# The last iterations of an attention stage in an order of their own on each engine

## The diff under test

Iteration 16 stays in the old form; iterations 17 to 21 are written out for each engine. On VectorE the second probe moves from before group 15's residual to behind its normalisation, and `search_h_near` from before the maxima of groups 13 and 14 to behind them. The transposed absolute values of groups 13 and 15 go to bank XT, which held x's transposes, while the others stay in `abs_ps`. On GpSimd the power for group 13's norm no longer stands behind the copy of candidates, and `ternary(1)`, which makes the second weight, moves to the end. On TensorE 22 products of 256 columns whose results nobody reads are put between the transposes (`keep_clock`).

```diff
--- before.py
+++ after.py
@@ -284,7 +284,7 @@
         def over_batches(t, n):
             return t[:, :].unsqueeze(1).to_broadcast([P, G, n])
 
-        def pipeline(eng, step_fn):
+        def pipeline(eng, step_fn, drain):
 
 
             first = DEPTH + 2 + DEPTH % 2
@@ -293,8 +293,12 @@
             with eng.Fori(first, NG - 1, 2) as i:
                 for k in range(2):
                     step_fn(i + k, k)
-            for i in range(NG, NG + DEPTH):
-                step_fn(i, i % 2)
+            step_fn(NG, NG % 2)
+            drain()
+
+        def abs_bank(g):
+
+            return XT if isinstance(g, int) and g in (NG - 3, NG - 1) else abs_ps
 
         def runs(g):
 
@@ -468,7 +472,6 @@
             def phase_a(i, r):
                 if runs(i):
                     x_variance(i, r)
-                if runs(i) or runs(i - H_NORM):
                     scales_of(i, r)
                 if isinstance(i, int) and i == 0:
                     value_bias()
@@ -484,9 +487,11 @@
                 if isinstance(i, int) and i == 7:
                     ternary_above(1)
                 if isinstance(i, int) and i == NG:
-                    ternary(1)
+                    scales_of(NG, r)
                 if runs(i - ATTEND):
                     h_variance(i - ATTEND, (r + ATTEND) % 2)
+                if isinstance(i, int) and i == NG:
+                    scales_of(NG + 1, 1 - r)
                 if runs(i - LARGEST):
                     keep_candidates(i - LARGEST, (r + LARGEST) % 2)
                 if isinstance(i, int) and i == 2:
@@ -494,7 +499,18 @@
                     pool.tensor_scalar(g_col[:, :], g_in, G_SCALE, 0.0, ALU.mult, ALU.add).then_inc(g_ready, 1)
                     search_tables()
 
-            pipeline(pool, phase_a)
+            def drain():
+
+                h_variance(NG - 2, 0)
+                scales_of(NG + 2, 0)
+                keep_candidates(NG - 5, 1)
+                h_variance(NG - 1, 1)
+                scales_of(NG + 3, 1)
+                for g in range(NG - 4, NG - 1):
+                    keep_candidates(g, g % 2)
+                ternary(1)
+
+            pipeline(pool, phase_a, drain)
 
 
             def scale(c, r):
@@ -602,8 +618,17 @@
                     if runs(i - lag):
                         stage(i - lag, (r + lag) % 2)
 
+            def drain():
+                exps(NG - 1, 1)
+                hT_affine(NG - 4, 0)
+                pT_copy(NG - 1, 1)
+                absolute(NG - 4, 0)
+                for g in range(NG - 3, NG):
+                    hT_affine(g, g % 2)
+                    absolute(g, g % 2)
+
             weights()
-            pipeline(act, phase_a)
+            pipeline(act, phase_a, drain)
 
             def phase_b(c):
                 for n in range(KB * c, KB * (c + 1)):
@@ -709,10 +734,11 @@
             def largest(g, r):
                 wait_apart(dve, cand1_ready, g - 1, dve_went_on)
                 wait_apart(dve, abs_full, g + 1, dve_went_on)
+                values = abs_bank(g)
                 is_last = isinstance(g, int) and g == NG - 1
                 dst = cand1[:, g * G * TOP:(g + 1) * G * TOP] if is_last else top_1[r]
                 for j in range(G):
-                    last = dve.max(dst[:, j * TOP:(j + 1) * TOP], abs_ps[:, j * T:(j + 1) * T])
+                    last = dve.max(dst[:, j * TOP:(j + 1) * TOP], values[:, j * T:(j + 1) * T])
                 last.then_inc(cand1_ready if is_last else top1_ready, 1)
 
             def weight_sums():
@@ -900,14 +926,31 @@
                         dve.wait_ge(tables, 11)
                         dve.wait_ge(cand1_ready, PROBED1[0])
                         first_probe(Q1, step1, 0, cand1, PROBED1[0], rank_h)
-                    if i == NG + 1 and stage is largest:
-                        dve.wait_ge(cand1_ready, PROBED1[1])
-                        second_probe(Q1, step1, 0, cand1, PROBED1[1], rank_h, MARGIN1)
-                    if i == NG + 3 and stage is h_norm:
-                        search_h_near(Q1, step1)
+
+            def drain():
+
+                largest_score(NG - 1, 1)
+                invert_sums(NG - 2, 0)
+                centre(NG - 1, 1)
+                residual(NG - 2, 0)
+                h_moments(NG - 2, 0)
+                h_norm(NG - 3, 1)
+                largest(NG - 5, 1)
+                invert_sums(NG - 1, 1)
+                residual(NG - 1, 1)
+                h_moments(NG - 1, 1)
+                h_norm(NG - 2, 0)
+                largest(NG - 4, 0)
+                h_norm(NG - 1, 1)
+                dve.wait_ge(cand1_ready, PROBED1[1])
+                second_probe(Q1, step1, 0, cand1, PROBED1[1], rank_h, MARGIN1)
+                largest(NG - 3, 1)
+                largest(NG - 2, 0)
+                search_h_near(Q1, step1)
+                largest(NG - 1, 1)
 
             rank_h, step1 = order_statistics(TOK * E)[0], Chain(dve, Q1["step"])
-            pipeline(dve, phase_a)
+            pipeline(dve, phase_a, drain)
 
             def slow_search(s, data, n_all):
 
@@ -1200,9 +1243,14 @@
                 pe.wait_ge(abs_ready, g + 1)
                 if isinstance(g, int) and g == 0:
                     pe.wait_ge(gamma_ready, 1)
-                wait(pe, top1_ready, g)
+                if isinstance(g, int) and g == NG - 3:
+                    pe.wait_ge(xT_out, NG)
+                elif isinstance(g, int) and g > NG - 3:
+                    pe.wait_ge(top1_ready, g - 1)
+                else:
+                    wait(pe, top1_ready, g)
                 for j in range(G):
-                    last = pe.transpose(abs_ps[:, j * T:(j + 1) * T], hT_abs[r][:, j * T:(j + 1) * T], ident[:, :])
+                    last = pe.transpose(abs_bank(g)[:, j * T:(j + 1) * T], hT_abs[r][:, j * T:(j + 1) * T], ident[:, :])
                 last.then_inc(abs_full, 1)
 
             def k_project(g, r):
@@ -1241,6 +1289,11 @@
                     last = pe.matmul(o_ps[:, j // 2, j % 2, :], pT[r][:, j * T:(j + 1) * T], v_sb[r][:, j, :], start=True, stop=True)
                 last.then_inc(o_full, 1)
 
+            def keep_clock(unused, n):
+
+                for _ in range(n):
+                    pe.matmul(unused[:, 0:2 * P], ones_bf[:, :], w12T[:, 0:2 * P], start=True, stop=True)
+
             def total(s, ready, n, columns, values, summed):
 
                 pe.wait_ge(s[ready], n)
@@ -1266,16 +1319,35 @@
                                    (p_transpose, SOFTMAX), (abs_transpose, LARGEST), (score, PROJECT)):
                     if runs(i - lag):
                         stage(i - lag, (r + lag) % 2)
-                    if stage is h_transpose and isinstance(i, int) and i == NG + 2:
-                        probe_total(Q1, 1)
 
                 if isinstance(i, int) and i == 2:
                     weight_totals()
-                if isinstance(i, int) and i == NG + 1:
-                    pe.wait_ge(centred, NG)
-                    probe_total(Q1, 0)
-
-            pipeline(pe, phase_a)
+
+            def drain():
+
+                attend(NG - 2, 0)
+                h_transpose(NG - 4, 0)
+                p_transpose(NG - 1, 1)
+                abs_transpose(NG - 5, 1)
+                pe.wait_ge(centred, NG)
+                probe_total(Q1, 0)
+                attend(NG - 1, 1)
+                h_transpose(NG - 3, 1)
+                pe.wait_ge(v_out, NG)
+                pe.wait_ge(w_quant, 1)
+                abs_transpose(NG - 4, 0)
+                abs_transpose(NG - 3, 1)
+                keep_clock(VV, 4)
+                h_transpose(NG - 2, 0)
+                keep_clock(VV, 6)
+                h_transpose(NG - 1, 1)
+                abs_transpose(NG - 2, 0)
+                probe_total(Q1, 1)
+                keep_clock(VV, 4)
+                abs_transpose(NG - 1, 1)
+                keep_clock(VV, 8)
+
+            pipeline(pe, phase_a, drain)
 
             def search_h_sums(s):
                 pe.wait_ge(s["above_counted"], 2)
```

## What the kernel has to compute

```python
# x: 64 batches x 128 tokens x 128 features; ctx: 64 x 77 x 128
x = x + attention(layernorm(x), ctx, ctx, mask)      # softmax(q k^T / sqrt(128)) v
h = layernorm(x) * ln_g + ln_b
# amax = 99.5% quantile of |h| over ALL elements, s = 127 / amax
h = clip(round(h * s), -128, 127) / s
z = gelu(h @ ternary(w1).T)
# the same again: a quantile of |z| over ALL elements, then
out = x + quantised(z) @ ternary(w2).T
```

## Where the time went without the edit

| | before |
|---|---|
| median of 3 runs | 218.5 us (218.21 to 219.0) |
| profiled execution, its own time | 219.38 us |
| its span in the trace | 217.6 us |
| VectorE busy | 190.3 us (87%) |
| TensorE busy | 165.7 us (76%) |
| ScalarE busy | 151.2 us (69%) |
| GpSimd busy | 86.4 us (40%) |

### One profiled run, no edit

One profiled execution on the slowest core, in us unless ns is written; L12 is line 12 of the kernel. 1 busy time (PEld: TensorE's weight loads), 2 busy tenths in 40 slices (PEclk: granted clock), 3 DMA queues, 4 the chain that ended last, 5 costly groups with the idle time before them and its releaser, 6 DMA issues. The chain is left out here.

```text
span 217.6 us, 4638 instructions
## 1 busy us (share of the span) xinstructions
PE 165.7 (76%) x1261; PEld 125.8 (58%) x1261; DVE 190.3 (87%) x706; ACT 151.2 (69%) x265; POOL 86.4 (40%) x167
## 2 busy tenths in 40 slices
PE   8999999999999999745334497677656593367883
PEld 8889999999999999733233132222213131157663
DVE  1379999999999999997587799999999879699994
ACT  2878899999999999524300188888865260499991
POOL 4568968644444445222000125555544200064420
PEclk9999999999999999975555569999999678558999
DMA  4853232322222100000000000000000000005776
GB/s 134 254 153 86 80 82 77 80 77 79 77 77 78 32 25 3 0 2 0 0 0 2 0 0 2 3 0 0 0 2 0 3 0 2 2 0 165 210 205 194
DMA packets 20319, 11.88 MB, mean 55 GB/s; under 512 B 1165, under 2 KB 20046, under 8 KB 20302
## 3 DMA queue, kind: packets, MB, share of 16 engines
q1 hardware_dynamic: 20302, 11.68, 19.0%
HBM read 7.48 MB, written 4.19 MB: 54 GB/s over the span
## 5 line engine op out<-in xcount | busy, mean ns | idle before, releaser
L611 ACT ACTIVATE h<-ps,deq 128x512 f32<-128x512 f32 x64 | 40.2, 685 | 34.3 <-PE ps L1362 33.4
L985 DVE MAX8 top<-ps 128x8 f16<-128x172 f32 (+1 forms) x180 | 45.6, 323 | 2.2 <-PE ps L1354 2.0
L1354 PE MATMUL ps<-w12T,hq 128*128 128x512 bf16 x64 | 21.9, 427 | 13.5 <-DVE top L985 10.3
L663 DVE BATCH_NORM_STATS2 h<-x_sb 128x6 f32<-128x256 f32 (+1 forms) x64 | 24.2, 419 | 7.1 <-DMA x_sb<-in_x 5.6
L416 POOL TENSOR_TENSOR h<-h,minus_half 128x8 f32<-128x8 f32 (+1 forms) x20 | 27.8, 1392 | 1.9 <-POOL h L403 0.3
L588 ACT ACTIVATE h<-x_sb,h 128x127 f32<-128x127 f32 (+1 forms) x64 | 26.2, 482 | 0.1
L1385 PE MATMUL ps<-w12T,h2q 128*128 128x128 bf16 x256 | 18.9, 234 | 7.6 <-DVE h2q L1113 7.2
L1385 PEld LDWEIGHTS ps<-w12T,h2q 128*128 128x128 bf16 x256 | 16.2, 105 | 10.2 <-DVE h2q L1113 7.2
L1362 PE MATMUL ps<-hq,w12T 128*128 128x512 bf16 x64 | 21.1, 413 | 0.0
L1354 PEld LDWEIGHTS ps<-w12T,hq 128*128 128x128 bf16 x64 | 4.9, 105 | 26.7 <-DVE top L985 11.2
L705 DVE TENSOR_SCALAR h<-x_sb,h 128x128 f32<-128x128 f32 (+1 forms) x64 | 18.8, 355 | 1.3 <-POOL h L416 1.3
(11 more groups left out here) (216 smaller groups left out, 373.1 us busy)
## 6 DMA issues: line engine op xcount, KB each, us to landing
x_sb<-in_x SPq DMA_DIRECT2D x16, 256.0 KB, 3.0
out_x<-x_sb SPq DMA_DIRECT2D x15, 256.0 KB, 2.3
h<-in_ctx SPq DMA_DIRECT2D x16, 154.0 KB, 2.2
h<-in_w SPq DMA_DIRECT2D x2, 256.0 KB, 3.8
out_x<-x_sb SPq DMA_DIRECT2D x2, 128.0 KB, 2.3
h<-in_wq_bq SPq DMA_DIRECT2D x1, 64.5 KB, 2.5
h<-in_wk_bk SPq DMA_DIRECT2D x1, 64.5 KB, 2.6
h<-in_wv SPq DMA_DIRECT2D x1, 64.0 KB, 2.9
```

The lines of the kernel that those rows point to most:

```text
L611: act.activation(h2[:, n * GT:(n + 1) * GT], bank[4 + n % ZT_BANKS], ACT.Gelu, scale=deq[:, 0:1]).then_inc(gelu_out, 1)
L663: last = dve.bn_stats(stat[:, j:j + 2, :].rearrange("p j c -> p (j c)"), group(x_sb, g, j, 2).rearrange("p (j e) -> p e j", j=2))
L985: last = dve.max(dst[:, at:at + TOP], ps[:, 2 * k:2 * k + 2, n:HID:SEG2])
L1354: last = pe.matmul(bank[2 * k + j], hq[r][:, t:t + T], w1T[:, :], start=True, stop=True)
```

## Measured

Faster: a run takes 1.6% less time than it did.

The changed kernel takes 214.7 us (median of 4 runs, 214.0 to 215.99), the kernel before 218.62 us (218.21 to 219.0) on the same chip. The ratio is 0.9843 with a 95% interval of 0.9807 to 0.9879: faster by 2.6 to 4.2 us. The profiled execution took 215.37 us, with a span of 213.6 us instead of 217.6.

The account below looks back on a forecast made before the run. The prediction took VectorE to bound the stage, idle only where the old order made it wait. From 218.5 us it took 4.1 for the order and 0.4 for the clock: 214.0 us, range 212.8 to 215.4.

Parts of the forecast that it names:

- the holes come from the orders of all engines together: Before the last maximum: VectorE idles only where the old fixed order makes it wait, 4.27 us in all.
- the clock adds a little: First steps of the threshold search: unread products hold TensorE's full clock into them, counted as 0.4 us gained.
- moving the ternary subtraction to the end costs nothing: GpSimd's second ternary weight, made last: no cost (0 us), as its reader comes later.
- 4.1 us for the order: Up to the last maximum: VectorE work moved into its holes, ending near 104.6 instead of 108.72 us.
- The way to a slower kernel: Clock falls anyway, 22 unread products delay transposes VectorE waits for: 4.7 us, giving 218.7 to 219.3 us; slower 0.03.

## Review

### Why the prediction was right, and which term was missed

**Direction and size.** Forecast were 214.0 us, 4.5 us less than before, and a range of 212.8 to 215.4; measured 214.7 us against 218.62, 3.9 us less, ratio 0.9843 (0.9807 to 0.9879). The stretch from the start of the first probe to the start of the first scaling, which holds the drain and the search, went from 33.42 to 28.99 us, 4.43 us less. The main cause is that VectorE, which bounds this stage, no longer stands idle: its four waits of 0.31, 1.28, 1.34 and 1.34 us before the last maximum are gone in the trace of the changed kernel, and the time from the first probe to the end of that maximum fell from 20.63 to 16.73 us.

**That the holes come from the orders of all engines together, held.** With only VectorE's two search pieces moved, holes of 1.28 us (GpSimd's power) and 1.34 us (transposes into the one bank) stood, and the stretch lost 1.79 of the 4.43 us. With GpSimd's old order put back into the full change, the hole before group 15's norm was there again with 1.27 us. With one bank instead of two, VectorE waited 2.34 us for group 14's transposes. The effects do not add up exactly: in both of these last kernels the TensorE clock had fallen before the search's first TensorE link, which costs 0.53 us each time, and with one bank it also fell during TensorE's wait.

**That the clock adds a little, held in the profiled execution; it was sized from too short a list.** The prediction counted 0.4 us, for the first steps of the search. From the end of the last maximum to the first scaling it was 0.53 us (12.79 to 12.26). This part is not safe: three further kernels with the same 22 products (second weight made early, GpSimd's old order, one bank) lost the clock before the first TensorE link of the search and took 12.78 or 12.79 us there, as the kernel before did. That the clock lasted long enough in the profiled execution of the full change is in part luck. The products did more than was counted, too: without them the stretch was 1.00 us longer (29.99 against 28.99 us), since at half clock a transpose also came too late and VectorE waited 0.39 us for it. The whole program shows none of this: 215.03 us, ratio 0.9823 (0.9785 to 0.9861), without the products. The products alone, 56 of them in the old order, held the clock past 110 us and took 1.41 us off the stretch; the median was 217.26 us beside 218.94, a ratio of 0.9937 (0.9895 to 0.9979). So the clock is a smaller part than the order, which keeps a gain of 3.43 us on the stretch without any product.

**That moving the ternary subtraction to the end costs nothing, was wrong.** The prediction looked only at who reads its result. GpSimd's subtraction runs from 100.78 to 102.06 us, and VectorE's first instruction of the near search, issued at 101.16, takes 1.32 instead of 0.62 us beside it: 0.70 us on the path. With the subtraction put back into iteration 16 it takes 0.62 us again. There, in the kernel before, the subtraction ran from 85.08 to 86.35 us beside VectorE instructions with at most one whole tensor in SBUF, and these were not slowed: four instructions of a residual took 1.12 us, and 1.13 us where GpSimd stood idle. This is the term that kept the time up to the last maximum at 3.90 us less, where 4.1 were forecast; without it, it was 4.62 us less. That exceeds the 4.27 us of holes by 0.35 us, which I put down to neighbours that overlap by about 0.1 us when nothing stands between them (the pair of maxima took 1.68 us in one piece, 0.89 each apart); that was only read, not tested.

The Trainium skill has this in SBUF — State Buffer, section "Who interferes with whom": a VectorE instruction with two inputs in SBUF contends with a GpSimd instruction that reads SBUF, and the port pair that the two engines share is an exclusive lock. The trace agrees in kind: this one reads the candidates in SBUF twice. In size, a wait until the end of GpSimd's instruction would have cost an estimated 102.06 - 101.16 = 0.90 us, and 0.70 us were measured; spans on GpSimd are rough.

**That the sum came so close is luck.** The prediction added 4.1 us for the order, 0.4 for the clock and 0 for the subtraction, 4.5 in all. On the stretch the order is worth about 4.13 us by the runs (3.43 us less without any product, and the 0.70 us of the slowed instruction on top, an estimate from two kernels), the products 1.00 us, and the subtraction takes 0.70 us away: 4.43 us. The clock counted too low and the subtraction not counted at all nearly cancel.

**The way to a slower kernel did not come about, but its mechanism is real.** It was said that the 22 unread products at half clock, an estimated 0.21 us each, could stand before transposes that VectorE waits for and cost 4.7 us (22 times 0.21 is 4.6). In the full change they ran at full clock and in gaps (six of them in 0.82 us). With one bank the clock did fall during TensorE's longer wait, and four products held up group 14's transposes by 0.85 us, which is the estimated 0.21 us each.

**Where the rest of the gain is.** The first probe itself came 0.29 us earlier (88.09 to 87.80). That lead is no work of the change as far as the traces show: it is there already near 38 us, where a normalisation starts at 37.92 instead of 38.23 us, far ahead of everything that was edited. And the stretch gained 4.43 us, so it is 4.72 us in all; the span gained 4.0 us. Stage B and its search took the same (68.64 and 68.62 us from the first scaling to that of stage C). Missing are 0.7 us at the very end: from the last VectorE instruction's end to the end of the span 2.79 us before and 3.52 us after. SyncE's last stores in the timeline of the kernel before:

```profile
214.44 0.98 SPq L375 DMA_DIRECT2D out_x<-x_sb  x2
```

and after:

```profile
209.71 1.48 SPq L379 DMA_DIRECT2D out_x<-x_sb  x2
```

Over all the profiled kernels that end took 2.8 to 3.5 us, short and long ones mixed (2.85 us without the products, 3.31 with GpSimd's old order), so I take it for scatter and not for a cost of the change; it was not tested by itself.

### What to carry to other kernels

At the end of a software pipeline, read the idle times of the bounding engine one by one with their releasers, and write the drain by hand so that independent work lies in each hole; reordering the bounding engine alone gave 1.8 us of 4.4 here, since the other queues' orders and a single bank made the other holes. Before a GpSimd instruction is moved, look at what VectorE does beside its new place: that its result is needed late says nothing about what it disturbs, and here it cost 0.70 us beside an instruction with two SBUF inputs. If unread products are to hold the TensorE clock, put them where the engine would wait anyway, and look at what they would delay if the clock has already fallen.

### What the runs showed of the hardware that was not expected

- VectorE's scalar_tensor_tensor on 384 columns of float32 in SBUF took 1.32 us in all four kernels where GpSimd's 512-column subtraction had started 0.38 us before it, and 0.62 us in the four where it had not.
- The granted clock fell at different distances from the same last products. The full change's last products ended at 101.65 us and the clock fell near 107.0; with the second weight made early they ended at 101.54 and the clock fell near 104.1, with TensorE idle until 104.83. That alone moved 0.5 us of search between the two profiles.
- The time at which the clock comes back in the later stages is as loose and costs more. The time from the first scaling to stage C took 67.1 to 68.6 us in kernels whose instructions there are the same. One part of it is the wait before the last group's maxima: the clock was back from 171.9 us on in the full change and from 168.9 us on with the second weight made early. In the timeline of the full change:

```profile
171.97 1.56 DVE L1028 MAX8 cand<-ps 128x8 f16<-128x172 f32 x6 [1.42 <-PE ps L1426]
```

and with the second weight made early:

```profile
170.18 1.55 DVE L1028 MAX8 cand<-ps 128x8 f16<-128x172 f32 x6 [0.44 <-PE ps L1426]
```

It is a likely reason why medians of these kernels differ by up to 1 us more or less than their drains do, and it is why effects below 1 us were read from the trace here and not from the totals.
